# Two tiles' projections in one PSUM bank, and GELU by token tiles, in a fused cross-attention block

**Trace summary.** The page is one execution under the profiler, slowest core; times in us unless marked ns, Lnnn a source line. Parts: engine busy times, 40 slices in busy tenths (PEclk is TensorE's granted clock), DMA queues, the critical chain, the costliest instruction groups (busy, mean ns, idle before and its releaser), DMA issues.

```text
span 1451.4 us, 20811 instructions
## 1 busy us (share of the span) xinstructions
PE 1376.7 (95%) x8052; PEld 639.5 (44%) x8052; DVE 601.0 (41%) x1395; ACT 1085.4 (75%) x1357; POOL 47.4 (3%) x70
## 2 busy tenths in 40 slices
PE   7999989998789999999999999999999999999998
PEld 5667766786432223333332332332333334433447
DVE  5656576677651204413332331451541343144132
ACT  3543434455359999999999999999888788788833
POOL 2010000001010000000000000000000000000000
PEclk9999999999989999999999999999999999999999
DMA  9410001001167100000010353601000000000000
GB/s 299 173 47 1 1 0 58 1 1 53 67 170 121 30 23 13 27 27 14 12 52 14 46 108 63 159 30 43 17 13 19 20 12 12 23 16 1 8 8 15
DMA packets 35044, 66.00 MB, mean 45 GB/s; under 512 B 6202, under 2 KB 20092, under 8 KB 34204
## 3 DMA queue, kind: packets, MB, share of 16 engines
q1 hardware_dynamic: 29580, 43.24, 13.3%
q0 software_dynamic: 5360, 21.37, 4.0%
HBM read 42.70 MB, written 22.02 MB: 45 GB/s over the span
## 4 chain that ended last, share of the span: by engine, by line
PE 80%; ACT 10%; DVE 6%; issue 3%; DMA 1%; DVEq 0%; SPq 0%; ACTq 0%
PE PS L1506 28%; PE PS L1489 20%; ACT PX L1023 7%; PE PS L1586 2%; PE PS L1561 2%; PE PS L1259 2%; PE PS L1262 2%; PE PS L1542 2%; PE PS L1272 2%; PE PS L1221 2%; PE PS L1223 1%; PE PS L1222 1%; PE PS L1544 1%; PE PS L1543 1%; PE PS L1692 1%
## 5 line engine op out<-in xcount | busy, mean ns | idle before, releaser
L1023 ACT ACTIVATE PX<-PS 128x1024 f32<-128x1024 f32 (+1 forms) x928 | 868.7, 1108 | 93.7 <-PE PS L1489 72.8
L1506 PE MATMUL PS<-PX,V 128*32 128x512 f32 (+1 forms) x3712 | 496.4, 607 | 5.4 <-ACT PX L1023 3.8
L1489 PE MATMUL PS<-QST,stack 50*128 50x512 f32 (+1 forms) x1856 | 376.0, 466 | 9.3 <-ACT PX L1023 8.5
L1489 PEld LDWEIGHTS PS<-QST,stack 50*128 50x128 f32 (+1 forms) x1856 | 154.9, 182 | 391.0 <-ACT PX L1023 357.0
L1506 PEld LDWEIGHTS PS<-PX,V 128*32 128x32 f32 (+1 forms) x3712 | 73.9, 108 | 149.7 <-issue 127.8
L2181 DVE COPY OT<-PS 128x512 f32<-128x512 f32 x32 | 22.1, 692 | 237.7 <-PE PS L1506 237.7
L851 ACT ACTIVATE PH<-PS 128x512 fp32r<-128x512 f32 (+1 forms) x52 | 31.2, 600 | 82.6 <-PE PS L1202 72.1
L2216 DVE RECIPROCAL REC<-REC 128x256 f32<-128x256 f32 x30 | 52.6, 1753 | 1.0
L1586 PE MATMUL PS<-W,HIDT 128*128 128x256 f32 x192 | 44.6, 385 | 4.6 <-ACT HIDT L1006 4.6
L869 ACT ACTIVATE TR<-PS,small 128x128 f32<-128x128 f32 x32 | 10.0, 364 | 51.1 <-PE PS L1262 51.1
L1907 DVE TENSOR_TENSOR PL<-PEXP,PH 128x512 fp32r<-128x512 f32 (+1 forms) x52 | 35.8, 689 | 28.4 <-ACT PEXP L852 27.7
(11 more groups left out here) (228 smaller groups left out, 1572.3 us busy)
## 6 DMA issues: line engine op xcount, KB each, us to landing
QST<-q_parts SPq DMA_DIRECT2D x192, 64.0 KB
q_parts<-PARTS POOLq DMA_DIRECT2D x16, 512.0 KB, 3.2
stack<-k_parts SPq DMA_DIRECT2D x24, 200.1 KB, 6.6
stack<-k_parts SPq DMA_DIRECT2D x18, 256.0 KB
k_parts<-KPARTS POOLq DMA_DIRECT2D x8, 512.0 KB, 3.2
v_cross<-V POOLq DMA_DIRECT2D x1, 3328.0 KB, 12.7
V<-v_cross SPq DMA_DIRECT2D x2, 1664.0 KB, 12.0
k_parts<-PARTS POOLq DMA_DIRECT2D x6, 512.0 KB, 3.4
```

What stands on the lines that cost most here:

```text
L1023: act.activation(exp_place(a, h)[0:kr, :, :], PS[0:kr, slot:slot + 2, :], ACT.Exp, scale=SCALE).then_inc(at["exp"], 1)
L1489: ins = pe.matmul(PS[0:kr, score_slot(a, h) + jj, :], KST[a][lo:lo + NROW, pair, kt * P:kt * P + kr].bitcast(F32R), QST[lo:lo + NROW, pair ...
L1506: ins = pe.matmul(PS[32 * j:32 * j + 32, 6, :], V[0:kr, kt, 2 * (g // 2 * GH + j) + g % 2, :], exp_place(a, 2 * (c * steps + t) + j // 2)[ ...
```

**Starting point.**

- median of 3 runs: 1451.71 us (1449.62 to 1452.48)
- profiled execution: time, span: 1453.02 us, 1451.4 us
- PE busy: 1376.7 us (95%)
- ACT busy: 1085.4 us (75%)
- DVE busy: 601.0 us (41%)
- PE clock granted, mean: 0.982 of full speed
- exponentials, L1023: 868.7 us busy, 928 instructions
- projection `y`, L1561: 31.6 us busy, 112 matmuls
- MLP output `o`, L1586: 44.6 us busy, 192 matmuls

**Reference program.**

```
x = L0(x, ctx)                                  # routed attention over the context, GRU-like gates, layer norm
h = layernorm(x, ln1); x = x + mha(h, h,   sa_wq..sa_wo, sa_bo)     # self: 2048 keys
h = layernorm(x, ln2); x = x + mha(h, ctx, ca_wq..ca_wo, ca_bo)     # cross: 1601 keys
h = layernorm(x, ln3)
h = gelu(h @ mlp_w1.T + mlp_b1, approximate=False) @ mlp_w2.T + mlp_b2    # 256 -> 1024 -> 256
return x + h
```

**Modification.**

`y` and `o` pieces now write one of the two 256-column halves of bank 7 (`in_pair`), and two of them stand in the same step with no wait between; VectorE takes both once the second is done. `y` goes from steps 5, 8, 11, 14 to 5, 5, 10, 10 in the self-attention, and from 5, 7, 9, 11 to 5, 5, 9, 9 in the cross-attention and in `LAST_REST`. `o` goes from 37, 41, 45, 49 to 37, 37, 45, 45. GELU is taken in four instructions, one for each tile of 128 tokens over all 1024 hidden units, instead of two, each over 512 hidden units and all 512 tokens; an `o` piece waits for its own tile's GELU alone.

```diff
-PARTS_OF = {"y": 1, "h": 1, "u": 2, "n": 2, "m": 2, "o": 4, "flag": 1, "w1": 1, "wq": 1}
+PARTS_OF = {"y": 1, "h": 1, "u": 2, "n": 2, "m": 2, "o": 1, "flag": 1, "w1": 1, "wq": 1}
 REST = [
-    {"y": [5, 8, 11, 14], "h": [19, 22], "u": [27, 27, 40, 40], "n": [54, 54]},
-    {"y": [5, 7, 9, 11], "h": [17, 18], "m": [20, 20, 22, 22, 24, 24, 27, 27, 29, 29, 31, 31, 33, 33, 35, 35],
-     "o": [37, 37, 37, 37, 41, 41, 41, 41, 45, 45, 45, 45, 49, 49, 49, 49]},
+    {"y": [5, 5, 10, 10], "h": [19, 22], "u": [27, 27, 40, 40], "n": [54, 54]},
+    {"y": [5, 5, 9, 9], "h": [17, 18], "m": [20, 20, 22, 22, 24, 24, 27, 27, 29, 29, 31, 31, 33, 33, 35, 35],
+     "o": [37, 37, 45, 45]},
 ]
-LAST_REST = {"y": [5, 7, 9, 11], "h": [16, 17], "u": [20, 20, 22, 22], "n": [30, 30], "flag": [36], "w1": [42, 45]}
+LAST_REST = {"y": [5, 5, 9, 9], "h": [16, 17], "u": [20, 20, 22, 22], "n": [30, 30], "flag": [36], "w1": [42, 45]}
...
+    def in_pair(i):
+
+        return PS[:, 7, i % 2 * D:(i % 2 + 1) * D]
+
...
             def gelu(q):
 
-                w = HID // P // 2
-                for half in range(2):
-                    act.wait_ge(at["unit_taken"], HID // P * q + w * (half + 1))
-                    act.activation(HIDT[:, half * w:(half + 1) * w], HIDT[:, half * w:(half + 1) * w], ACT.Gelu) \
-                        .then_inc(at["gelu"], 1)
+                act.wait_ge(at["unit_taken"], HID // P * (q + 1))
+                for i in range(TPC):
+                    tile = HIDT[:, :, i * P:(i + 1) * P]
+                    act.activation(tile, tile, ACT.Gelu).then_inc(at["gelu"], 1)
...
-                        ins = pe.matmul(PS[:, 7, 0:D], ONF[:, g, i * P:(i + 1) * P], WOP[:, g, :],
+                        ins = pe.matmul(in_pair(i), ONF[:, g, i * P:(i + 1) * P], WOP[:, g, :],
...
-                    if part % 2 == 0:
-                        pe.wait_ge(at["gelu"], 2 * q + 1 + part // 2)
+                    pe.wait_ge(at["gelu"], q * TPC + i + 1)
                     for k in share(HID // P):
-                        ins = pe.matmul(PS[:, 7, 0:D], HIDT[:, k, i * P:(i + 1) * P], W2[:, k, :],
+                        ins = pe.matmul(in_pair(i), HIDT[:, k, i * P:(i + 1) * P], W2[:, k, :],
...
-                        if held is not None and part == 0:
+                        second = kind in ("y", "o") and i % 2 == 1
+                        if held is not None and part == 0 and not second:
                             bank7_taken(*held)
...
-                    ve.wait_ge(at["y"], q * TPC + i + 1)
-                    ve.tensor_tensor(XH[:, i, :], PS[:, 7, 0:D], row(("L1_xattn_sa_bo", "L1_xattn_ca_bo")[a]),
+                    ve.wait_ge(at["y"], q * TPC + i // 2 * 2 + 2)
+                    ve.tensor_tensor(XH[:, i, :], in_pair(i), row(("L1_xattn_sa_bo", "L1_xattn_ca_bo")[a]),
                                      ALU.add).then_inc(at["y_taken"], 1)
...
-                    ve.wait_ge(at["mlp"], q * TPC + i + 1)
-                    ve.tensor_tensor(XH[:, i, :], PS[:, 7, 0:D], row("L1_xattn_mlp_b2"), ALU.add) \
+                    ve.wait_ge(at["mlp"], q * TPC + i // 2 * 2 + 2)
+                    ve.tensor_tensor(XH[:, i, :], in_pair(i), row("L1_xattn_mlp_b2"), ALU.add) \
                         .then_inc(at["mlp_taken"], 1)
```

**Forecast.** Prediction: ScalarE paces plain steps, TensorE nearly level; `y` 5.5 us slower less `o` 4 us gained gives about +1.5 us, so 1453.0 us, range 1448.0 to 1457.5; faster 0.22, within 0.2% 0.5, slower 0.28.

**Outcome.** The edit hardly moved the run time (-0.25%).

The kernel became faster: 1446.62 us median of 20 runs (1442.71 to 1451.49) against 1451.38 us of the kernel before (20 runs, 1446.47 to 1454.34), ratio 0.9975 with a 95% interval of 0.9965 to 0.9984, that is 2.3 to 5.1 us less (the ratio is that of the means, 1446.91 and 1450.52 us). The forecast was 1453.0 us, inside 0.2%, with 1448.0 as its lower bound. Single runs of one kernel scatter by 4 us each way, and the mean granted clock of TensorE goes with it: the runs of the new kernel near 1442.7 us had 0.987 to 0.988, those above 1451 us 0.981 to 0.982. In the traces the clock is halved for a few microseconds at places that differ from run to run.

A forecast was written before the change was run, and what follows sets the result against it.

The forecast's parts named there:

- What bounds the stage: Where the change acts, TensorE and ScalarE nearly level; ScalarE paces plain steps, 0.94 us an exponential, and a TensorE piece starves it.
- what the lead hides: Score halves made ahead hide about 0.6 us whatever a piece's length; each pairing gives up one allowance, less some 0.2 drain.
- The tile at step 41: Cross-attention: with the second `o` tile moved to step 37, ScalarE's pause of 3.1 us at step 41 goes.
- The pair at step 45: Cross-attention: two `o` tiles paired at step 45 pause ScalarE 6.8 us against 6.3 before, a loss of 0.5 a chunk.
- Under GELU: Two `o` tiles beneath GELU, table load and three exponentials: ScalarE pauses about 1.3 us; four GELU instructions cost perhaps 0.1 a chunk.
- `y` in the cross stage: Cross stage: 8 `y` pairs lose about 0.3 us each, part of the 5.5 us slower for all `y`.
- In the self-attention: Self-attention: 6 `y` pairs lose about 0.5 us each, part of the 5.5 us slower for all `y`.
- The other side: If the lead refills deeper over longer gaps, pairs hide 1.2 us, `y` costs nothing, `o` gains 4 to 5: 1447 us; faster 0.22.

**Why the prediction was wrong.**

The main cause of the measured gain is the MLP output's second tile. In the kernel before it stood at a step of its own (41) and cost ScalarE 3.4 us of exponentials in each of three chunks; now it runs in the other half of the same PSUM bank right behind the first tile, beneath GELU (3.90 us), the table load (1.28 us) and three exponentials whose scores are ready (2.84 us), and costs 1.2 us: pauses of 0.71 and 0.30 us, and 0.19 us for two GELU instructions more. With the `o` pairs and GELU by tiles put in alone, the stretch of the cross-attention from step 30 to 51 fell from 60.93 to 58.83 us in every chunk and the kernel took 1443.59 us, ratio 0.9957 (0.9943 to 0.9972). With `y` in pairs alone it took 1452.26 us, ratio 1.0016 (1.0003 to 1.0028). The full change is the sum: 6.4 us gained, 3.2 us given back, 3.2 net, where the times say 2.3 to 5.1.

- What bounds the stage: right. ScalarE paces plain steps and a piece on TensorE makes it pause; both parts of the change act through these pauses.
- The step that failed is the size of what the lead hides, the three score halves that TensorE has made ahead of ScalarE. The prediction took it as a piece's duration less ScalarE's pauses, 1.13 - 0.43 for a `y` tile and 3.7 - 3.1 for an `o` tile, and so booked "0.6 us whatever the piece's length", lost once for each pairing. But the pauses are not all that ScalarE loses. In a row an exponential starts 0.90 to 0.92 us after the one ahead of it, which takes 1.02 to 1.08 us and so is still running; at a pause that overlap of 0.1 to 0.2 us is lost as well, and an `o` piece causes two pauses. And a piece's duration holds the drain of its last matmul. The timeline of the kernel before, an `o` tile at a step of its own (45):

```profile
1120.24 6.52 ACT L1023 ACTIVATE PX<-PS 128x1024 f32<-128x1024 f32 x7 [0.28 <-PE PS L1506]
1125.49 3.72 PE L1586 MATMUL PS<-W,HIDT 128*128 128x256 f32 x16
1129.14 0.74 PE L1489 MATMUL PS<-QST,stack 50*128 50x512 f32 x4
1129.69 1.03 ACT L1023 ACTIVATE PX<-PS 128x1024 f32<-128x1024 f32 x1 [2.92 <-PE PS L1489]
```

From the exponential ahead of these rows, which starts at 1118.94, to the one at 1129.69 are 10.75 us and 8 exponentials. Less 8 x 0.906 us, the distance of the starts in the row of seven (6.52 us are 6 such distances and the last one's 1.08), the tile costs 3.50 us, where the pauses add up to 3.20. The next scores start 3.65 us after the tile's first matmul, so the lead hides 0.15 us here. The tile at step 41 costs 3.4 us by the same count, and the lead hides 0.3 us. Neither is 0.6.
- The pair at step 45: forecast 0.5 us worse than two single tiles in each chunk. With that pairing alone the chunk was as long as before within 0.2 us (60.87 against 60.93 in two chunks, 61.14 in one). The pair costs 6.96 us and two singles 7.00: the 0.15 us of lead lost are won back by one drain less, as the next scores start 7.11 us after the pair's first matmul, against 2 x 3.65.
- The tile at step 41: forecast 3.1 us gained, measured 3.4, by the same slip.
- Under GELU: forecast a pause of 1.3 us and 0.1 us for two instructions more. Measured 0.71 + 0.30 us and 3.90 for 3.71 us of GELU, nearly right; the two further instructions cost about 0.1 us each. The Trainium skill, "ScalarE: Activation LUTs", section "Step-by-step: what each stage is for", says that each element costs the same whatever the function. The rows agree roughly: exponentials of 1024 elements a partition start 0.90 to 0.92 us apart, and GELU tiles of as many take 0.975 us each.
- `y` in the cross stage: forecast 0.3 us a pair, measured 0.3 (0.57 to 0.68 for two). In the self-attention: forecast 0.5 us a pair, measured 0.14 (35.88 to 36.15 us for two). There each single tile but the first held TensorE for 1.06 us and cost 0.59 us by the starts, so it had hidden 0.47 us and not 0.7: the tiles stood three steps apart, and three plain steps give back at most 3 x (1.81 - 1.66) = 0.45 us of lead, by ScalarE's 1.81 and TensorE's 1.66 us a step. The second pair, with five steps to refill, hides 0.51 us (1.92 us less a cost of 10.47 - 10 x 0.906 = 1.41). The two pairs cost 3.1 us against 2.6 for the four single tiles, and the next piece, at step 19, finds more lead and gives 0.2 us back (0.42 us instead of 0.59). Together `y` was forecast at 5.5 us and is 3.2.
- The other side was named, 1447 us from `y` costing nothing and 4 to 5 us of `o`. The time was met, by another road: `y` does cost 3 us, and `o` gives 6.4.

The slips (in each chunk a gain of 3.4 for 3.1 at step 41, a loss of 0 for 0.5 at step 45 and of 1.2 for 1.4 under GELU, and 3.2 for 5.5 in `y`) all point the same way, which is why a sum of +1.5 became -3.2. The first two, and the self-attention's share of `y`, come from booking too much lead to a single tile. The pause under GELU is smaller than forecast mainly because the two tiles take 7.14 us there, where the forecast counted 7.4.

GELU by tiles isn't the cause by itself: alone it made the `o` stretch 0.2 us longer where the clock stayed whole, and the kernel took 1459.43 us, at a lower mean clock. With the pairs kept and GELU in halves again the stretch was 1.0 to 1.3 us shorter than before, so with two tiles to run the earlier start is worth about another 1 us. Nor are the steps the cause by themselves: with the same steps and GELU by tiles but one place in the bank for all tiles, the kernel took 1448.86 us, ratio 0.9996 (0.9985 to 1.0006), since each second tile waited for VectorE to read the first and ScalarE's pauses grew by 0.86 us.

What stays open: the means differ by 3.6 us, 0.4 us more than the stretches add up to, well inside the interval. Both profiled executions had the clock halved for 6.8 us in all in the cross-attention; whether the change makes that rarer wasn't separated from scatter. Nor is it known why one chunk was 0.3 us longer than the other two with the late pair alone.

**What to carry to other kernels.**

Price a piece that interrupts a paced engine by the distance between the starts of that engine's instructions, less their number times the back-to-back pitch, not by the idle time shown before one of them: here 3.4 us against 3.1 for one tile; the same reading booked 0.5 us for a pairing that cost nothing, and the forecast's sign hung on such terms. Work that fits beneath a stretch in which the paced engine does something else (here GELU and its table loads) should be filled up with as much as is ready, and two short outputs in one PSUM bank save VectorE's turn between them, 0.86 us each here. Where pieces have no such cover, pairing is worth only the drain it saves, and costs something if the lead was still refilling between the single pieces.

**What the runs showed of the hardware that was not expected.**

With GELU by tiles alone the granted clock fell to half for 10 us behind the GELU, in one of three chunks of the profiled execution, and the other timed runs were 7 to 9 us slower still, at a mean granted clock of 0.975 to 0.978 against 0.985. It differs from the kernel before only in GELU's four instructions and in a first `o` tile that starts 0.86 us earlier, so that TensorE idles 0.69 us ahead of the tile and 1.39 us behind it instead of 1.55 and 0.34. That the idle time is the cause is not shown: the other two chunks of the same execution had the same idle stretches at a whole clock, and in the kernel before the 1.55 us did no harm. In the full change, with the second tile put into that stretch, the clock stayed whole there:

```profile
1228.00:1238.00 10.00, 9.31 (x52) 6.56 (x52) 0.64 (x2) 9.25 (x10) 0.00 (x0) 1.00 0.01 2
1238.00:1248.00 10.00, 9.95 (x70) 2.73 (x62) 2.64 (x6) 9.70 (x11) 1.08 (x2) 1.00 0.21 67
```

These are windows of the kernel after around the same GELU, with the columns as above: PEclk is 1.00 in both, and TensorE is busy for 9.31 of 10 us beneath the GELU.
